# Second attention of a six-block kernel: q and k projected transposed, values for two heads at a time, the rotary exchange moved to DMA

## The chip, the cores and the metric

The kernel runs on one core of one Trainium2 chip. The metric is the device time of one execution in microseconds (us). A core has TensorE (PE, matrix products; its weight loads are listed as PEld), VectorE (DVE), ScalarE (ACT), GpSimd (POOL) and SyncE (SP, which here only issues DMAs). Each engine works through its own instructions in order and waits for the others at semaphores. Products write to eight PSUM banks of 128 partitions x 512 fp32 values.

## The reference, cut to what matters

Six blocks follow one another on x of 4 batches x 512 rows x 256 columns: a mixture of experts, a first attention, the mixture again, a sparse feed-forward block, the second attention, and the feed-forward block again. Only the second attention is touched by the change:

```python
def _L1_attn_ref(h, wq, bq, wk, bk, wv, bv, wo, bo, ln_g, ln_b):   # 16 heads of 128
    residual = h                                 # h = layernorm(x)
    mu = jnp.mean(h, axis=-1, keepdims=True)
    var = jnp.mean(jnp.square(h - mu), axis=-1, keepdims=True)
    x = (h - mu) * jax.lax.rsqrt(var + EPS) * ln_g + ln_b
    q = (x @ wq.T + bq).reshape(b, s, N_HEADS, D_K)
    k = (x @ wk.T + bk).reshape(b, s, N_HEADS, D_K)
    v = (x @ wv.T + bv).reshape(b, s, N_HEADS, D_K)
    q = rope(q)                                  # x * cos + x_rot * sin, the halves of 64 exchanged
    k = rope(k)
    attn = jnp.einsum('bihd,bjhd->bhij', q, k) * scale
    attn = jnp.where(causal[None, None], -jnp.inf, attn)
    attn = jax.nn.softmax(attn, axis=-1)
    o = jnp.einsum('bhij,bjhd->bihd', attn, v).reshape(b, s, N_HEADS * D_K)
    return o @ wo.T + bo + residual

x = x + _L1_attn_ref(_layernorm(x), ...)
```

## The kernel before, in words

Each block is one stage of the program; the second attention is `mha`. All products there are made of three: a value is split into a high part (fp32r) and a low part, and high x high, high x low and low x high are summed (`mm3`, lines 61 to 63).

The stage starts with its weights. The four matrices of 2 MB lie in memory as the reference has them, so each is loaded to `slot`, turned by TensorE in 128x128 pieces (`Turn`, L144), copied to the high part by ScalarE (L150) and subtracted to the low part by VectorE (L161). In the meantime VectorE makes the statistics of all 16 row tiles. Then the rows of batch 0 are normalized (`normal`, on VectorE) and turned to `xT` (`Turned`, L290 to L310).

The heads run in one order over 4 batches x 16 heads, written as a software pipeline: `step(n)` works on head n and prepares the next three. TensorE in a step turns the probabilities of head n (L1074), makes the scores of head n+1 (L61 to L63 on `kT` and `qT`, with the causal mask by L1035), multiplies the probabilities by the values (L1098), turns q and k of head n+2 (`turn_qk`, L1797), projects q, k and v of head n+3 in four row tiles (`project`, 24 products of 384 columns, and a bias product per tile, L1790) and projects head n out (`project_out`: split, 12 products, L61 to L63; or for the last four heads of a batch with weights kept whole, L1165). ScalarE evacuates: the projection to `raw` (L1874), the turned probabilities (L1082), exponentials (L1050), the output (L1109). GpSimd multiplies by the cosine and adds (L1930, L1932) and makes the low part of v (L1935). VectorE multiplies the exchanged halves by the sine (L1951), finds maxima (L1041), scales the probabilities (L1061) and makes low parts (L1088, L1143, L1955, L1958). There are no DMAs while the heads run.

The PSUM banks 2, 3 and 4 serve in turn for projected rows, turned q and k and turned probabilities, so each use waits until the one ahead is evacuated. At a change of batch the rows of the next one are normalized by VectorE in the step of head 12 (`normal`), turned by TensorE in that of head 13, and the projections follow.

## Time and profile before

| what | us |
|---|---|
| median of three runs (2437.67 to 2446.62) | 2446.02 |
| the profiled execution | 2439.19 |
| its span, first to last instruction | 2437.5 |
| TensorE busy, whole span | 2243.6 (92%) |
| VectorE busy | 1752.0 (72%) |
| ScalarE busy | 1285.2 (53%) |
| GpSimd busy | 883.4 (36%) |
| mean granted clock of TensorE, share of 2.4 GHz | 0.956 |

Busy time is counted over the whole program, so the shares are means over six stages with different limits. What a change in one stage does is read from that stage: from the distance between repeated instructions, from what each engine does in that stretch, and from what ended its waits. A row of the timeline gives the start, the duration, the engine, the line, the operation, what it writes and reads, and how many neighbouring instructions of that form were merged. Durations include the time to the last result, so neighbours on one engine overlap a little: the distance of their starts is what one costs the engine.

### The profile page before, as it was taken

The numbers are of one execution on the slowest core, as the hardware profiler recorded it, in microseconds if no ns is written. First come the engines' busy times: TensorE is split into PE (matmuls) and PEld (weight loads), VectorE is DVE, ScalarE is ACT, GpSimd is POOL, SyncE is SP. The second block draws the span as 40 slices with busy tenths as digits, with TensorE's granted clock in tenths as the row PEclk, the third lists the DMA queues.
The fourth block names the chain that finished last, engine by engine and source line by source line (L and its number), as shares of the span: only waits on it lengthen the run. The fifth ranks groups of instructions, "written<-read, shape, count | busy, mean of one in ns | idle before, by whom it ended". The sixth has DMA issues, their size and how long they took to land. (4 is left out here: it accounts for less than half of the span.)

```text
span 2437.5 us, 42358 instructions
## 1 busy us (share of the span) xinstructions
PE 2243.6 (92%) x14214; PEld 2051.8 (84%) x14214; DVE 1752.0 (72%) x3649; ACT 1285.2 (53%) x2998; POOL 883.4 (36%) x1090
## 2 busy tenths in 40 slices
PE   7999978999999979999889689999999999998796
PEld 6888767989898968888678679989989998997686
DVE  6544546888788877444588768878877887886785
ACT  4333256767676764332344456656655665664452
POOL 3100013323232313000044456656655665664344
PEclk9999888999999988999899889999999999999898
DMA  5000220000000001000200200000000000000001
GB/s 178 1 0 0 58 74 11 0 11 0 11 0 0 0 36 62 1 0 0 70 1 1 79 1 0 0 1 0 0 0 1 0 0 0 1 0 31 22 1 35
DMA packets 28545, 41.95 MB, mean 17 GB/s; under 512 B 10850, under 2 KB 25572, under 8 KB 26084
## 3 DMA queue, kind: packets, MB, share of 16 engines
q1 hardware_dynamic: 28452, 40.78, 5.0%
q8 instruction: 50, 0.82, 0.1%
q14 instruction: 43, 0.35, 0.0%
HBM read 35.01 MB, written 2.10 MB: 15 GB/s over the span
## 5 line engine op out<-in xcount | busy, mean ns | idle before, releaser
L1930 POOL TENSOR_TENSOR mha_raw<-mha_raw,mha_cos 128x256 f32<-128x256 f32 x256 | 202.2, 790 | 102.0 <-DVE mha_part L1951 102.0
L527 ACT ACTIVATE moe_silu<-bank 128x512 f32<-128x512 f32 x112 | 67.2, 600 | 322.2 <-PE bank L63 322.2
L608 DVE TENSOR_TENSOR moe_h<-moe_silu,bank 128x512 f32<-128x512 f32 x112 | 77.0, 688 | 199.2 <-ACT moe_silu L527 198.5
L1874 ACT ACTIVATE mha_raw<-bank 128x384 f32<-128x384 f32 x256 | 123.0, 491 | 161.1 <-PE bank L1790 101.2
L1932 POOL TENSOR_TENSOR mha_raw<-mha_raw,mha_part 128x256 f32<-128x256 f32 x256 | 199.2, 778 | 20.1
L1951 DVE TENSOR_TENSOR mha_part<-mha_raw,mha_sin 128x256 f32<-128x256 f32 x256 | 142.5, 574 | 77.2 <-ACT mha_raw L1874 76.4
L61 PE MATMUL bank<-mha_wqkv_hi,mha_xT_hi 128*128 (+1 forms) x512 | 180.6, 353 | 2.9 <-DVE mha_xT_lo L310 1.6
L1515 POOL TENSOR_TENSOR mla_q_sin<-mla_q,mla_sin 128x128 f32<-128x128 f32 x128 | 56.1, 459 | 349.5 <-ACT mla_q L1443 349.5
L61 PE MATMUL bank<-moe_xT_hi,moe_w_hi 128*128 128x512 f32 x448 | 180.7, 403 | 0.0
L62 PE MATMUL bank<-moe_xT_lo,moe_w_hi 128*128 128x512 f32 x448 | 179.5, 401 | 0.0
L63 PE MATMUL bank<-moe_xT_hi,moe_lo 128*128 128x512 f32 x448 | 178.2, 398 | 0.0
L63 PE MATMUL bank<-mha_wqkv_hi,mha_xT_lo 128*128 (+1 forms) x512 | 173.1, 338 | 0.0
L62 PE MATMUL bank<-mha_wqkv_lo,mha_xT_hi 128*128 (+1 forms) x512 | 173.0, 338 | 0.0
L1061 DVE TENSOR_SCALAR mha_core_p<-mha_core_p,mha_core_inv 128x512 f32<-128x512 f32 (+3 forms) x256 | 162.0, 653 | 6.8
L1050 ACT ACTIVATE mha_core_p<-bank,mha_core_neg_max 128x512 f32<-128x512 f32 (+3 forms) x256 | 134.7, 530 | 58.9 <-DVE mha_core_neg_max L1041 58.9
L1050 ACT ACTIVATE mla_core_p<-bank,mla_core_neg_max 128x512 f32<-128x512 f32 (+3 forms) x256 | 134.3, 527 | 49.6 <-DVE mla_core_neg_max L1041 49.6
L1088 DVE TENSOR_TENSOR mla_core_pT_lo<-bank,mla_core_pT_hi 128x384 fp32r<-128x384 f32 (+1 forms) x192 | 114.9, 599 | 61.0 <-ACT mla_core_pT_hi L1082 60.4
L1935 POOL TENSOR_TENSOR mha_v_lo<-mha_raw,mha_v_hi 128x512 fp32r<-128x512 f32 x64 | 82.5, 1289 | 203.4 <-ACT mha_v_hi L1879 203.4
L879 POOL TENSOR_TENSOR ffn_h_lo<-ffn_h,ffn_h_hi 128x512 fp32r<-128x512 f32 x64 | 102.4, 1630 | 133.9 <-ACT ffn_h_hi L833 133.9
L1082 ACT ACTIVATE mla_core_pT_hi<-bank 128x384 fp32r<-128x384 f32 (+1 forms) x192 | 101.0, 526 | 92.7 <-PE bank L1074 92.5
L61 PE MATMUL bank<-moe_w_hi,moe_h_hi 128*128 128x256 f32 x448 | 129.0, 288 | 5.2 <-DVE moe_h_lo L618 5.2
L1041 DVE TENSOR_REDUCE mla_core_neg_max<-bank 128x1 f32<-128x512 f32 (+3 forms) x256 | 118.5, 484 | 14.9 <-PE bank L1035 8.3
(321 smaller groups left out, 7952.8 us busy)
## 6 DMA issues: line engine op xcount, KB each, us to landing
moe_nat<-in_L_ffn_tiles SPq DMA_DIRECT2D x4, 1536.0 KB, 12.7
moe_nat<-in_L_ffn_tiles SPq DMA_DIRECT2D x4, 1152.0 KB, 9.7
mla_batch<-mla_down SPq DMA_DIRECT2D x4, 640.0 KB, 3.2
x<-in_L_attn_hidden_states SPq DMA_DIRECT2D x4, 512.0 KB, 8.2
mla_nat_o<-in_L_attn_w_o SPq DMA_DIRECT2D x1, 2048.0 KB, 10.4
ffn_nat_g<-in_L_ffn_w_gate SPq DMA_DIRECT2D x2, 1024.0 KB, 7.7
ffn_nat_u<-in_L_ffn_w_up SPq DMA_DIRECT2D x2, 1024.0 KB, 10.0
ffn_nat_d<-in_L_ffn_w_down SPq DMA_DIRECT2D x2, 1024.0 KB, 12.7
```

The lines of the kernel that those rows point to most:

```text
L61: pe.matmul(out, w[0], x[0], start=start, stop=False, skip_group_check=True)
L62: pe.matmul(out, w[0], x[1], start=False, stop=False, skip_group_check=True)
L63: return pe.matmul(out, w[1], x[0], start=False, stop=stop, skip_group_check=True)
L879: pool.tensor_tensor(hs[q][1][:, j, :], h[q][:, j, :], hs[q][0][:, j, :].bitcast(F32), ALU.subtract).then_inc(s_lo, 1)
L1041: last = dve.tensor_reduce(self.neg_max[:, i:i + 1], self.score(i), AX_X, ALU.max, negate=True)
L1050: last = act.activation(self.row(i), self.score(i), ACT.Exp, bias=self.neg_max[:, i:i + 1], scale=1.0, accum_out=self.sum[:, i:i + 1])
L1061: last = dve.tensor_scalar(self.row(i), self.row(i), self.inv[:, i:i + 1], None, ALU.mult)
L1088: dve.tensor_tensor(self.pT[1][:, col:col + width], self.turn_bank[part][:, 0:width], self.pT[0][:, col:col + width].bitcast(F32), ALU.sub ...
L1874: act.activation(raw[:, t, :], t_bank[t][:, 0:W3], ACT.Copy).then_inc(s_raw, 1)
L1930: pool.tensor_tensor(mine, mine, cos[:, t, :].unsqueeze(1).broadcast_to([P, 2, DK]), ALU.mult).then_inc(s_cos, 1)
L1932: pool.tensor_tensor(raw[:, t, 0:QK], raw[:, t, 0:QK], part[:, t, :], ALU.add).then_inc(s_qk, 1)
L1951: dve.tensor_tensor(four(part[:, t, :]), four(raw[:, t, 0:QK])[:, :, ::-1, :], table, ALU.mult).then_inc(s_sin, 1)
```

## The change

Weights are laid out by the host: for a pair of heads 8 columns of 256, with the four turned pieces of q and k, the values of both heads, and the output weights. Nothing is turned in the kernel any more. Five of eight pairs are loaded in the stage ahead, three at the start; pairs 0 and 1 are split into high and low part at the start, the other six by pieces of 128x896 within the steps of heads 0 to 11 of batch 0 (ScalarE the high part, VectorE the low part, both from SBUF). The output weights of odd heads stay whole.

q and k are projected transposed: weights are the stationary side, the 512 rows of the batch the moving one, six products of 512 columns each. The bias is added by ScalarE on evacuation to `raw`. The halves of a transposed head lie on different partitions, so SyncE copies `raw` to `swapped` with the partition halves exchanged, two DMAs of 128 KB for k and two for q. GpSimd multiplies `swapped` by the sine and adds, VectorE multiplies `raw` by the cosine in place, ScalarE and VectorE then make the high and low parts from `raw` in SBUF. The values are projected for two heads at a time, half of the rows in each step, as the last thing in TensorE's step; ScalarE and VectorE evacuate them at the end of their own step. The normalization of a batch is made by ScalarE in the step of head 12, with its factors worked out by VectorE and GpSimd ahead; VectorE then updates the residual (`keep`). The heads of a batch are written out instead of looped; batch 0, batches 1 and 2 (one loop) and batch 3 are three copies.

The core of the diff:

```diff
+        weights.hold(outer, "all", max(weights.size, following.size_ahead))
+        nat = weights.nat
+        w_hi, w_lo = sb("w_hi", [P, PAIRS, ODD_AT], F32R), weights.rounded("lo", [P, PAIRS, PAIR])
...
-            for i, m in enumerate("qkv"):
-                for k in range(KD):
-                    for g in range(0, H, 4):
-                        split = lambda x: x[:, k, :].rearrange("p (h m d) -> p h m d", h=H, m=3)[:, g:g + 4, i, :]
-                        groups.append(([(slot[i % 2][:, g + j, k * P:(k + 1) * P], j * P) for j in range(4)],
-                                       lambda bank: bank[:].rearrange("p (h d) -> p h d", h=4), *[split(x) for x in wqkv]))
...
+                with sp.Fori(0, B * H) as n:
+                    for i in range(2):
+                        sp.wait_ge(s_raw, n * 2 + i + 1)
+                        for (a0, a1), (b0, b1) in (HALVES, HALVES[::-1]):
+                            sp.dma_start(swapped[a0:a1, i, :], raw[b0:b1, i, :]).then_inc(s_swapped[i], 16)
...
+                def project(p, u, i):
+                    first = u % 2 * 2 * D + (1 - i) * D
+                    for k in range(KD):
+                        last = mm3(pe, qk_bank[i][:], [of_pair(y, p, first + k * P, P) for y in (w_hi, w_lo)], x.k(k), k == 0, k == KD - 1)
+                    last.then_inc(s_proj, 1)
+                def project_values(p, i):
+                    for t in range(2):
                         for k in range(KD):
-                            mm3(pe, t_bank[t][:, 0:W3], x.k(k, slice(t * P, (t + 1) * P)),
-                                [y[:, k, bass.ds(h * W3, W3)] for y in wqkv], k == 0, False)
-                        if t == 0:
-                            pe.wait_ge(s_chosen, n + 1)
-                        pe.matmul(t_bank[t][:, 0:QK], chosen[:], bqk[:], start=False, stop=True,
-                                  skip_group_check=True).then_inc(s_proj, 1)
-                def turn_qk(n):
-                    pe.wait_ge(s_qk, n * TB + TB)
-                    for i, bank in ((1, k_bank), (0, q_bank)):
-                        for t in range(TB):
-                            last = pe.transpose(bank[:, t * P:(t + 1) * P], raw[:, t, i * DK:(i + 1) * DK], c.ident[:])
-                        last.then_inc(s_turned, 1)
-                pe.wait_ge(s_norm, TB)
+                            last = mm3(pe, v_bank[:, t * D:(t + 1) * D], x.k(k, slice((2 * i + t) * P, (2 * i + t + 1) * P)),
+                                       [of_pair(y, p, V_AT + k * D, D) for y in (w_hi, w_lo)], t == 0 and k == 0, k == KD - 1)
+                    last.then_inc(s_v, 1)
...
                     def project_out():
-                        if tail is None:
-                            core.pe_project(pe, n, [at(y, h) for y in wo], b * SPLIT + h + 1)
+                        if u % 2 == 0:
+                            core.pe_project(pe, n, [of_pair(y, pair(0), O_AT, D) for y in (w_hi, w_lo)], b * PAIRS + pair(0) + 1)
                         else:
-                            core.pe_project(pe, n, [at(wo_last, h - SPLIT)], last=tail == H - 1)
-                    read(2)
-                    if left == 2:
-                        pe.wait_ge(s_qk_lo, n * 2 + 4)
+                            core.pe_project(pe, n, [of_pair(nat, pair(0), ODD_AT, D)], last=tail == H - 1)
...
+                    def next_values():
+                        if tail == H - 4:
+                            project_values(PAIRS - 1, 0)
+                            pe.wait_ge(s_v_lo, n + 3)
+                            project_values(PAIRS - 1, 1)
+                        elif tail != H - 3 and left > 2:
+                            project_values(pair(2), u % 2)
...
+                        pe.wait_ge(ln.done, b * TB + 2 * TB)
                         x.pe(pe, b + 1)
+                    elif left > 3:
+                        if first and tail is None:
+                            pe.wait_ge(s_w_lo, pair(3) * 2 + 2)
+                        project(pair(3), u + 3, 0)
                     if left > 1:
                         core.pe_scores(pe, n + 1, 2)
                     if boundary:
                         project_out()
                         pe.wait_ge(x.lo, b * KD + 2 * KD)
-                    if left > 2:
-                        turn_qk(n + 2)
-                    if tail is None:
-                        project(n + 3, h + 3, tiles=range(1))
-                    if not boundary:
-                        project_out()
-                    if tail is None:
-                        project(n + 3, h + 3, tiles=range(1, TB))
-                    elif left > 3:
-                        project(n + 3, (h + 3) % H)
+                        for i in range(2):
+                            project(0, 0, i)
+                        return
+                    if left > 3:
+                        project(pair(3), u + 3, 1)
+                    project_out()
+                    next_values()
...
+                def split(p, i):
+                    act.activation(piece_of(w_hi, p, i), piece_of(nat, p, i), ACT.Copy).then_inc(s_w_hi, 1)
+                def take_raw(n, head, earlier=True):
+                    for i in range(2):
+                        act.wait_ge(s_proj, n * 2 + i + 1)
+                        if earlier:
+                            act.wait_ge(s_qk_lo, n * 2 + i - 1)
+                        act.activation(raw[:, i, :], qk_bank[i][:], ACT.Identity, bias=bias_of[i][:, head:head + 1], scale=1.0).then_inc(s_raw, 1)
...
                 def take_qk(n):
-                    for i, (dst, bank, by) in enumerate(((kT, k_bank, scale), (qT, q_bank, 1.0))):
-                        act.wait_ge(s_turned, n * 2 + i + 1)
-                        act.activation(dst[0][:], bank[:], ACT.Copy, scale=by).then_inc(s_qk_hi, 1)
+                    for i, (dst, by) in enumerate(((kT, scale), (qT, 1.0))):
+                        act.wait_ge(s_rot, n * 2 + i + 1)
+                        act.activation(dst[0][:], raw[:, i, :], ACT.Copy, scale=by).then_inc(s_qk_hi, 1)
...
+                    if first and tail is None:
+                        split(pair(4), u % 2)
                     if left > 1:
                         core.act_exp(act, n + 1, 0)
...
                     if left > 2:
                         take_qk(n + 2)
-                        take_values(n + 2, u)
-                    if left > 1:
-                        core.act_exp(act, n + 1, 2)
                     if left > 3:
-                        take(n + 3)
-                all_heads(act, step)
+                        take_raw(n + 3, head(3))
+                    if tail == H - 4:
+                        take_values(n + 2, 1, 0)
+                        take_values(n + 3, 1, 1)
+                    elif tail != H - 3 and left > 2:
+                        take_values(n + 2, (u // 2 + 1) % 2, u % 2)
+                    if tail == H - 4 and not last:
+                        normal(b + 1, lambda t: at(c.x, (b + 1) * TB + t))
...
-                    for t in range(TB):
-                        mine = raw[:, t, 0:QK].rearrange("p (m d) -> p m d", m=2)
-                        pool.wait_ge(s_sin, n * TB + t + 1)
-                        pool.tensor_tensor(mine, mine, cos[:, t, :].unsqueeze(1).broadcast_to([P, 2, DK]), ALU.mult).then_inc(s_cos, 1)
-                        pool.wait_ge(s_cos, n * TB + t + 1)
-                        pool.tensor_tensor(raw[:, t, 0:QK], raw[:, t, 0:QK], part[:, t, :], ALU.add).then_inc(s_qk, 1)
-                    choose(h + 1)
-                    pool.wait_ge(s_v, n + 1)
-                    pool.tensor_tensor(v[u % 2][1][:], raw[:, :, QK:W3], v[u % 2][0][:].bitcast(F32), ALU.subtract).then_inc(s_v_lo, 1)
...
+                def turn(n):
+                    for i in range(2):
+                        pool.wait_ge(s_swapped[i], n * 32 + 32)
+                        pool.tensor_tensor(swapped[:, i, :], swapped[:, i, :], sin[:], ALU.mult).then_inc(s_sin, 1)
+                    for i in range(2):
+                        pool.wait_ge(s_sin, n * 2 + i + 1)
+                        pool.wait_ge(s_cos, n * 2 + i + 1)
+                        pool.tensor_tensor(raw[:, i, :], raw[:, i, :], swapped[:, i, :], ALU.add).then_inc(s_rot, 1)
...
+                def split(count, p, i):
+                    dve.wait_ge(s_w_hi, count + 1)
+                    dve.tensor_tensor(piece_of(w_lo, p, i), piece_of(nat, p, i), piece_of(w_hi, p, i).bitcast(F32),
+                                      ALU.subtract).then_inc(s_w_lo, 1)
+                def turn_by(n, i):
+                    dve.wait_ge(s_raw, n * 2 + i + 1)
+                    dve.wait_ge(s_swapped[i], n * 32 + 32)
+                    dve.tensor_tensor(raw[:, i, :], raw[:, i, :], cos[:], ALU.mult).then_inc(s_cos, 1)
...
+                    dve.tensor_tensor(qT[1][:], raw[:, 1, :], qT[0][:].bitcast(F32), ALU.subtract).then_inc(s_qk_lo, 1)
+                def low_values(job, of, i):
+                    dve.wait_ge(s_v_hi, job + 1)
+                    dve.tensor_tensor(v[of][1][:, 2 * i:2 * i + 2, :], v_bank[:].rearrange("p (t d) -> p t d", t=2),
+                                      v[of][0][:, 2 * i:2 * i + 2, :].bitcast(F32), ALU.subtract).then_inc(s_v_lo, 1)
...
                     core.dve_pT(dve, n, 0)
                     core.dve_pT(dve, n, 1)
+                    if left > 2:
+                        turn_by(n + 2, 0)
                     if left > 1:
                         core.dve_max(dve, n + 1, 0)
                     core.dve_pT(dve, n, 2)
+                    if left > 2:
+                        turn_by(n + 2, 1)
+                    if first and tail is None:
+                        split(n + 4, pair(4), u % 2)
                     if left > 1:
                         core.dve_max(dve, n + 1, 1)
                         core.dve_norm(dve, n + 1, 0)
...
+                    if tail == H - 4:
+                        low_values(n + 2, 1, 0)
+                        low_values(n + 3, 1, 1)
+                    elif tail != H - 3 and left > 2:
+                        low_values(n + 2, (u // 2 + 1) % 2, u % 2)
                     if tail == H - 4 and not last:
-                        normal(b + 1)
```

TensorE, within a step of a middle head, at the end of the product with the values. `mha_raw` holds the projected rows, `mha_kT` and `mha_qT` the turned k and q. Before:

```order
L1035 MATMUL bank<-causal_r,ident_r 128x128
L1794 REGISTER_ALU
L1797 MATMUL bank<-ident,mha_raw 128x128 x8
L61 ISA
L61 MATMUL bank<-mha_wqkv_hi,mha_xT_hi 128x384
L62 REGISTER_ALU
L62 MATMUL bank<-mha_wqkv_lo,mha_xT_hi 128x384
L63 MATMUL bank<-mha_wqkv_hi,mha_xT_lo 128x384
```

After, the same place; `mha_w_hi` and `mha_lo` are the two parts of a pair's weights:

```order
L63 MATMUL bank<-mha_xT_hi,mha_lo 128x512
L61 MATMUL bank<-mha_kT_hi,mha_qT_hi 128x256
L62 MATMUL bank<-mha_kT_lo,mha_qT_hi 128x256
L63 MATMUL bank<-mha_kT_hi,mha_qT_lo 128x256
L1020 MATMUL bank<-causal_r,ident_r 128x128
L61 MATMUL bank<-mha_xT_hi,mha_w_hi 128x512
L62 MATMUL bank<-mha_xT_lo,mha_w_hi 128x512
L63 MATMUL bank<-mha_xT_hi,mha_lo 128x512
L61 MATMUL bank<-mha_xT_hi,mha_w_hi 128x512
```

The eight transposes are gone, the products are 512 columns wide with the weights stationary, and k's projection stands ahead of the last scores, q's behind them.

VectorE, from the end of one step into the next. `mha_core_pT_lo` is the low part of the turned probabilities, `mha_part` the exchanged halves times the sine. Before:

```order
L1061 TENSOR_SCALAR mha_core_p<-mha_core_p,mha_core_inv 128x256
L1949 ISA
L1951 TENSOR_TENSOR mha_part<-mha_raw,mha_sin 128x256
L1949 REGISTER_ALU
L1951 TENSOR_TENSOR mha_part<-mha_raw,mha_sin 128x256
L1949 REGISTER_ALU
L1951 TENSOR_TENSOR mha_part<-mha_raw,mha_sin 128x256
L1949 REGISTER_ALU
L1951 TENSOR_TENSOR mha_part<-mha_raw,mha_sin 128x256
L1088 TENSOR_TENSOR mha_core_pT_lo<-bank,mha_core_pT_hi 128x384
L1088 TENSOR_TENSOR mha_core_pT_lo<-bank,mha_core_pT_hi 128x512
```

After, in a step of the first batch:

```order
L1046 TENSOR_SCALAR mha_core_p<-mha_core_p,mha_core_inv 128x256
L1977 TENSOR_TENSOR mha_v_lo<-bank,mha_v_hi 128x512
L1073 TENSOR_TENSOR mha_core_pT_lo<-bank,mha_core_pT_hi 128x384
L1073 TENSOR_TENSOR mha_core_pT_lo<-bank,mha_core_pT_hi 128x512
L1966 TENSOR_TENSOR mha_raw<-mha_raw,mha_cos 128x512
L1026 TENSOR_REDUCE mha_core_neg_max<-bank 128x1
L1073 TENSOR_TENSOR mha_core_pT_lo<-bank,mha_core_pT_hi 128x384
L1966 TENSOR_TENSOR mha_raw<-mha_raw,mha_cos 128x512
L1959 TENSOR_TENSOR mha_lo<-mha_nat_nat,mha_w_hi 128x896
L1026 TENSOR_REDUCE mha_core_neg_max<-bank 128x1 x2
```

The four sine products at the step's end are gone; the low part of the values stands there now, two cosine products between the evacuations, and in batch 0 the split of a weight piece (L1959) ahead of the second maximum.

GpSimd, one head. Before:

```order
L1930 TENSOR_TENSOR mha_raw<-mha_raw,mha_cos 128x256
L1932 TENSOR_TENSOR mha_raw<-mha_raw,mha_part 128x256
L1923 ISA
L1923 COPY mha_chosen<-mha_head_is 128x128
L1934 REGISTER_ALU
L1935 TENSOR_TENSOR mha_v_lo<-mha_raw,mha_v_hi 128x512
```

After:

```order
L1952 ISA
L1935 TENSOR_TENSOR mha_swapped<-mha_swapped,mha_sin 128x512 x2
L1937 ISA
L1939 TENSOR_TENSOR mha_raw<-mha_raw,mha_swapped 128x512
L1937 REGISTER_ALU
L1939 TENSOR_TENSOR mha_raw<-mha_raw,mha_swapped 128x512
L1952 REGISTER_ALU
L1952 COMPARE_AND_BRANCH
```

Eight products and sums of 256 columns, a copy and the values' low part became four operations of 512 columns, the first two of which wait for DMAs.

## Rows read from the trace of the kernel before

**Rows 1.** Stretches: length, busy us (instructions) of PE, PEld, DVE, ACT, POOL; PEclk; DMA.
```profile
1368.00:1400.00 32.00, 21.88 (x128) 19.41 (x128) 28.09 (x66) 18.18 (x32) 9.09 (x16) 0.80 0.50 150
1800.00:2000.00 200.00, 193.28 (x1301) 186.52 (x1300) 162.03 (x350) 119.36 (x295) 120.28 (x152) 0.98 0.00 0
```

**Rows 2.** Timeline of TensorE over one head: start, us, engine, line, operation.
```profile
1700.01 1.06 PE L1797 MATMUL bank<-ident,mha_raw 128*128 128x128 f32 x8
1700.82 0.42 PE L61 MATMUL bank<-mha_wqkv_hi,mha_xT_hi 128*128 x1
...
1701.95 0.28 PE L1790 MATMUL bank<-mha_bqk,mha_chosen 128*128 128x256 f32 x1
1702.07 0.27 PE L61 MATMUL bank<-mha_wo_hi,mha_core_oT_hi 128*128 x1
...
1703.49 0.34 PE L61 MATMUL bank<-mha_wqkv_hi,mha_xT_hi 128*128 x1
...
1706.99 0.93 PE L1074 MATMUL bank<-ident,mha_core_p 128*128 128x128 f32 x7
...
1711.20 0.34 PE L1098 MATMUL bank<-mha_core_pT_hi,mha_v_hi 128*128 128x384 f32 x1
...
1712.21 1.09 PE L1797 MATMUL bank<-ident,mha_raw 128*128 128x128 f32 x8
```

**Rows 3.** Timeline of VectorE and GpSimd in the same head.
```profile
1706.55 0.43 DVE L1951 TENSOR_TENSOR mha_part<-mha_raw,mha_sin 128x256 f32<-128x256 f32 x1 [0.67 <-ACT mha_raw L1874]
1707.72 0.83 DVE L1951 TENSOR_TENSOR mha_part<-mha_raw,mha_sin 128x256 f32<-128x256 f32 x1 [0.74 <-ACT mha_raw L1874]
1708.47 1.14 DVE L1088 TENSOR_TENSOR mha_core_pT_lo<-bank,mha_core_pT_hi 128x384 fp32r<-128x384 f32 x2
...
1710.13 0.54 DVE L1088 TENSOR_TENSOR mha_core_pT_lo<-bank,mha_core_pT_hi 128x384 fp32r<-128x384 f32 x1
...
1707.54 0.73 POOL L1930 TENSOR_TENSOR mha_raw<-mha_raw,mha_cos 128x256 f32<-128x256 f32 x1
```

**Rows 4.** Timeline: start of the stage, and of the feed-forward stage behind it.
```profile
1368.42 5.32 DVE L179 BATCH_NORM_STATS2 mha_ln_stats<-x 128x6 f32<-128x256 f32 x16 [11.32 <-PEq L2049]
1404.14 1.97 PE L290 MATMUL bank<-ident,mha_xn 128*128 128x128 f32 x8 [5.04 <-DVE mha_xn L1968]
1408.84 0.69 PE L61 MATMUL bank<-mha_wqkv_hi,mha_xT_hi 128*128 128x384 f32 x1 [1.58 <-DVE mha_xT_lo L310]
1437.50 0.93 PE L1074 MATMUL bank<-ident,mha_core_p 128*128 128x128 f32 x7
...
2248.70 1.41 DVE L244 BATCH_NORM_STATS2 ffn_ln_stats<-x 128x6 f32<-128x256 f32 x4 [1.00 <-PEq L2049]
2252.22 0.20 POOL L266 TENSOR_TENSOR ffn_ln_shift<-ffn_ln_mean,ffn_ln_rstd 128x4 f32<-128x4 f32 x1
```

**Rows 5.** Timeline at the first change of batch: output copies of heads 12 and 0.
```profile
1588.79 0.69 ACT L1109 ACTIVATE mha_core_oT_whole<-bank,mha_bv 128x512 f32<-128x512 f32 x1 [1.09 <-PE bank L1098]
1604.08 0.45 PE L1098 MATMUL bank<-mha_core_pT_hi,mha_v_hi 128*128 128x128 f32 x1 [4.80 <-DVE mha_core_pT_lo L1088]
1651.06 0.69 ACT L1109 ACTIVATE mha_core_oT_hi<-bank,mha_bv 128x512 fp32r<-128x512 f32 x1 [0.64 <-PE bank L1098]
```

**Rows 6.** Timeline: an output projection with whole weights.
```profile
1589.89 1.89 PE L1165 MATMUL bank<-mha_wo_last,mha_core_oT_whole 128*128 128x256 f32 x8
```

**Rows 7.** Groups, 1450 to 2200: count | busy us, mean ns | idle before.
```profile
L1935 POOL TENSOR_TENSOR mha_v_lo<-mha_raw,mha_v_hi 128x512 fp32r<-128x512 f32 x58 | 74.8, 1290 | 191.0 <-ACT mha_v_hi L1879 191.0
L1958 DVE TENSOR_TENSOR mha_qT_lo<-bank,mha_qT_hi 128x512 fp32r<-128x512 f32 x58 | 39.5, 681 | 0.0
```

**Rows 8.** DMAs from SBUF to SBUF: issues, KB, us to landing; an issue's ns.
```profile
mla_batch<-mla_down SPq DMA_DIRECT2D x4, 640.0 KB, 3.2
mla_wo_lo_hi<-mla_wo_hi SPq DMA_DIRECT2D x1, 1024.0 KB, 7.3
...
L1332 SPq DMA_DIRECT2D mla_batch<-mla_down x3: 486/491/523, 373.1 to 650.3; - x3
```

433 lines of the change are left out of this document (217 added, 216 removed).

## Prediction, made before the changed kernel ran

> **What bounds the kernel now.** I read the stretches first [rows 1], then one head on TensorE [rows 2], then the port that VectorE and GpSimd share [rows 3], then the start of the stage [rows 4]. The changed stage (line prefix mha) runs from 1368.42 [rows 4] to the last sum at about 2248. From 1800 to 2000 us TensorE is busy 193.3 of 200 us at a granted clock of 0.98, while VectorE has 162, ScalarE 119 and GpSimd 120 [rows 1]. So in the heads TensorE is the bound. One head is the distance between the transposes of q and k of neighbouring heads: 1712.21 - 1700.01 = 12.2 us [rows 2]. Two other places are not TensorE: the start, where it does 21.9 us of work in 32 at a clock of 0.80 [rows 1], and the three changes of batch. There the four heads from 1588.79 to 1651.06 take 62.3 us instead of 48.8, 13.5 us extra, of which 4.8 is one wait of TensorE [rows 5].
>
> **The change, part by part.**
>
> *TensorE in a head.* The eight transposes go: 1700.01 to the first product behind them at 1700.82, 0.81 us. The four bias products go at a pitch of 0.12 (1701.95 to 1702.07): 0.48. The projection itself was 24 products of 384 columns; 1703.49 to 1706.99 holds 18 of them and three bias products, so (3.50 - 0.36)/18 = 0.174 each, 4.18 us. Now it is 12 products of 512 columns, at 0.174 x 512/384 = 0.232, and 12 of 256 at 0.12: 4.22. It costs the same [rows 2]. The output projection without split takes 1.89 to its last end, some 1.6 of pitch against 12 x 0.12 = 1.44 [rows 6]; four heads more in sixteen use it, 0.04 per head. TensorE's own sum is 12.2 - 0.81 - 0.48 + 0.04 + 0.04 = 11.0 us, of which I keep 10.9, since the pitch of 256 columns is a rounded 0.12.
>
> *What comes late instead.* The values of the next pair are now the last thing in a step, and their evacuation stands ahead of the next head's work on VectorE. From the end of that projection: drain 0.16 (a product of 256 columns is 0.28 long at its pitch of 0.12), ScalarE's copy 0.60 (a copy with bias of the same size took 0.69 [rows 5]), VectorE's low part about 0.60 (0.68 [rows 7], less some overlap), then the two evacuations, a maximum and a third evacuation, which took 1708.47 to 1710.67 = 2.2 [rows 3], and new among them one cosine product, 0.60: 4.2 us with handoffs of 0.04. TensorE meanwhile does 1706.99 to 1711.20 = 4.2 [rows 2] before it needs the third evacuation. So the seam just closes, if the cosine product waits for nothing. But it does. Where VectorE's product of two SBUF operands starts alone it takes 0.43 for 256 columns (1706.55); started while GpSimd held a 0.73 us product (1707.54) it took 0.83 (1707.72) and ended 0.28 behind GpSimd's end [rows 3]. The later one waits for the whole instruction. The cosine product (VectorE) and the sine product (GpSimd) are released by the same DMA, GpSimd is idle then, and its product is 1.29 us long at 512 columns [rows 7]. Cost 0 to 1.3 a head; I take 0.55, as VectorE reaches the place near the middle of it.
>
> *The swap by DMA.* No row has a 128 KB copy. Nearest: 640 KB over 128 partitions lands in 3.2 us, 1024 KB over 64 partitions in 7.3; an issue takes 0.49 [rows 8]. If 128 partitions move at twice the rate of 64, the two rows give some 200 KB/us at 64 and a base of 1.6 to 2.0: 2.4 for one half copy, about 2.9 for the pair; bounds 2.0 and 7.3. The row buffer is single, so a head is also at least this loop: raw copy 0.69, pair 2.9, sine, sine, add, add 4 x 1.29 = 5.2, port waits 0.5, ScalarE's high part 0.65 (between the copy and the copy with bias), VectorE's low part 0.68, handoffs 0.3: 10.9, beneath the seam by little.
> By the Trainium skill (SBUF — State Buffer, "Can I just issue two DMAs to hit both halves?") two transfers on the two halves of the partitions serialize. An estimate by that page, 0.65 us per half at its 196 GB/s behind a fixed 2 us, puts the pair at 3.3 and the loop at 11.3, and with the q pair queued behind the k pair near 12: some 15 us less gain. No row of this trace has two such copies at once.
>
> *Sum for a head:* 10.9 + 0.1 + 0.55 = 11.55 us, 0.65 less than now. That holds for the 36 heads of batches 2 to 4 that are not at a change of batch: 36 x 0.65 = 23 us.
>
> *First batch.* Twelve heads also split a piece of 128x896: ScalarE about 0.95, hidden, since it has 40% idle. VectorE 0.15 + 896 x 1.03 ns = 1.07 (from 0.43 at 256 and 0.68 at 512 [rows 3, 7]), a product of two SBUF operands while GpSimd has four 1.29 us products to do, so it mostly finds the port taken and waits for the rest of one, about 0.9. It stands ahead of the second maximum, on which exponentials, raw copies and the next projection hang. So 13.55 a head; the first two heads have no swap under way and I give them 3 us more each. 12 x 13.55 + 6 - 12 x 12.2 = 22 us lost.
>
> *Start.* Now: 1368.42 to the first projection at 1408.84 (40.4), to the first probability transposes at 1437.50 (28.7) [rows 4]. The weight transposes and two of four weight loads in that stretch go. What remains is the normalization of one batch. The same code in the next stage has its shift ready 2252.42 - 2248.70 = 3.7 us from its start [rows 4]; the second variance and its root add about 2.3, ScalarE's four rows 2.1, transposes to the first projection 4.7 (1404.14 to 1408.84): 12.8. Behind that, two rounds of projection, swap, turning and splitting, 12 to 13 each: about 25. Gain 27.6 + 3.7 = 31.
>
> *Changes of batch.* The normalized rows come from ScalarE a head earlier, so the wait of 4.8 goes; the rest of the extra (8.7) I leave, against it stand two projections of values in one step. 62.3 - (46.2 + 8.1) = 8, three times 24. The last four heads I cost at nothing.
>
> Loads: three 1 MB pieces come at the stage's start beneath head 0 and are first split in the first batch; nothing waits, unless they took over 20 us.
>
> Total: 31 - 22 + 23 + 24 = 56 us. The profiled execution took 2439.2 (span 2437.5 and 1.7 around it), between the runs' 2437.7 and their median 2446.0. 2439 - 56 = **2383 us**.
>
> **Rivals.**
> 1. *VectorE is in time and TensorE's 10.9 is all.* For: 0.1 us is all the seam lacks without the port. Against: both products hang on one DMA. Heads 11.0 (36 x 1.2 = 43), first batch 11.6 with its 6 extra (+1), changes 26: 2439 - 101 = 2338.
> 2. *VectorE becomes the bound.* It is busy 162/200 x 12.2 = 9.9 a head [rows 1]; it loses four sine products (1.4 of pitch) and gains two cosine products (1.2), the values' low part (0.6) and loses a quarter of an output split (0.2): 10.1. Some seven of its operations need the shared port while GpSimd holds it 5.2 of 12 us; at 0.3 each that is 12.2, as now. Then only the start and the changes gain: 31 - 30 + 17: 2421.
> 3. *Slower: the swap is late.* If the pair lands later than about 4.3 us, the loop is over 12.8, and 64 x 0.6 eats the start and the changes; at the 7.3 of the other copy [rows 8] the loop is 15.3 and the time near 2439 + 64 x 3.1 - 40 = 2597. Against: that copy moves eight times the bytes, and the 640 KB one lands in 3.2.
> That TensorE's work does not shrink is excluded: the order of its instructions shows the transposes and bias products gone. TensorE's clock: 0.98 with 3% idle, 0.80 with 32% [rows 1]; a first batch with 20% idle may see 0.9, 12.1 us of work, still under 13.55.
>
> **How the numbers follow.** My case (2350 to 2410) 0.55; rival 1 0.15; rival 2 0.18; rival 3 0.07 with its milder forms near no change 0.05. The range takes in rival 1's end and nearly all of rival 2: 2338 to 2420. This kernel's measurement tells 0.5% (12 us) from no change. Faster by more: 0.55 + 0.15 + 0.18 = 0.88; within: 0.05; slower: 0.07.
>
> **What would show it.** Right: heads of 11.3 to 11.8 us in batches 2 to 4 with a wait of TensorE of about half a microsecond for VectorE's third evacuation; cosine products with a median near 1.0 instead of 0.68; first-batch heads near 13.5; the first projection 13 us into the stage; pairs landing within 3 us. Wrong: heads of 11.0 without that wait (rival 1), VectorE without idle time (rival 2), GpSimd's sine product waiting for DMA with everything else behind it (rival 3), or a first batch as short as the others.

## The result, and the profile after

The changed kernel takes 2424.41 us (median of six runs, 2417.12 to 2427.85); the kernel before on the same chips 2440.88 (2437.67 to 2446.62). The ratio is 0.9915, with an interval of 0.9900 to 0.9931: 16.5 us less by the medians, some 21 by the ratio, where 56 were forecast. The profiled execution took 2426.7, its span is 2424.6 us, 12.9 less than before.

The two stretches that answer to [rows 1], the columns as there; the stage now begins at 1381.84:

```profile
1382.00:1414.00 32.00, 16.30 (x60) 13.33 (x60) 15.46 (x34) 11.89 (x19) 9.56 (x9) 0.63 0.39 133
1800.00:2000.00 200.00, 187.23 (x1144) 163.25 (x1144) 152.08 (x335) 121.55 (x280) 93.56 (x65) 0.97 0.19 43
```

In the heads TensorE is busy for 6 us less of 200 and no other engine is near its limit. The start is thinner than before: TensorE is busy for 16.3 of 32 us (before: 21.9), at a lower granted clock (0.63, before 0.80).

An output copy is ScalarE's evacuation of one head's product with the values, so there is one per head, and the distances give the heads [rows 5]. Those of heads 0, 12, 16, 31, 32 and 63, from the timeline of ScalarE:

```profile
1439.44 0.69 ACT L1094 ACTIVATE mha_core_oT_hi<-bank,mha_columns 128x512 fp32r<-128x512 f32 x1 [0.73 <-PE bank L1083]
...
1607.03 0.69 ACT L1094 ACTIVATE mha_core_oT_hi<-bank,mha_columns 128x512 fp32r<-128x512 f32 x1 [0.54 <-PE bank L1083]
...
1661.98 0.69 ACT L1094 ACTIVATE mha_core_oT_hi<-bank,mha_columns 128x512 fp32r<-128x512 f32 x1 [0.54 <-PE bank L1083]
...
1844.02 0.69 ACT L1094 ACTIVATE mha_core_oT_whole<-bank,mha_columns 128x512 f32<-128x512 f32 x1 [0.54 <-PE bank L1083]
...
1862.51 0.69 ACT L1094 ACTIVATE mha_core_oT_hi<-bank,mha_columns 128x512 fp32r<-128x512 f32 x1 [1.80 <-PE bank L1083]
...
2231.38 0.69 ACT L1094 ACTIVATE mha_core_oT_whole<-bank,mha_columns 128x512 f32<-128x512 f32 x1 [1.95 <-PE bank L1083]
```

The first output copy comes 57.6 us after the stage's start (before: 74.1). The first batch takes 167.6 us from head 0 to head 12 (before: 146.3), the first change of batch 54.95 (before: 62.3). A middle head takes 11.50 to 11.99, mostly 11.53 (before: 12.12 to 12.28). One step sticks out: head 31 to head 32 took 18.49 us. The row of TensorE behind that copy, and the instruction packets in the DMA queues from 1844 to 1862 (packets, MB, share):

```profile
1855.59 1.75 PE L1059 MATMUL bank<-ident,mha_core_p 128*128 128x128 f32 x7 [3.64 <-issue]
```

```profile
q8 instruction: 4, 0.07, 1.6%
q14 instruction: 6, 0.05, 0.9%
```

TensorE stood still for 3.64 us for which no semaphore answers. This is where the loop over batches 1 and 2 jumps back over sixteen written-out heads. The kernel before writes out eight a batch, four of them in a loop of their own. Its loop over batches jumps back at the first two changes, and the steps there took 14.86 and 14.68; at the third, where the code goes straight on, the step took 13.37.

The start, from the timeline of TensorE and VectorE (answers to [rows 4]):

```profile
1395.52 0.79 PE L61 MATMUL bank<-mha_xT_hi,mha_w_hi 128*128 128x512 f32 x1 [1.65 <-DVE mha_xT_lo L294]
...
1404.12 1.78 DVE L1966 TENSOR_TENSOR mha_raw<-mha_raw,mha_cos 128x512 f32<-128x512 f32 x1 [1.28 <-DMA mha_swapped<-mha_raw]
1405.83 0.68 DVE L1977 TENSOR_TENSOR mha_v_lo<-bank,mha_v_hi 128x512 fp32r<-128x512 f32 x1
...
1406.56 0.58 PE L61 MATMUL bank<-mha_w_hi,mha_xT_hi 128*128 128x256 f32 x1 [5.05 <-DVE mha_v_lo L1977]
...
1414.21 1.40 DVE L228 BATCH_NORM_STATS2 mha_ln_stats<-x 128x6 f32<-128x256 f32 x4
...
1422.57 1.34 DVE L1026 TENSOR_REDUCE mha_core_neg_max<-bank 128x1 f32<-128x512 f32 x3
...
1424.12 0.58 PE L61 MATMUL bank<-mha_kT_hi,mha_qT_hi 128*128 128x256 f32 x1 [7.73 <-ACT mha_core_p L1035]
1432.49 0.55 PE L1059 MATMUL bank<-ident,mha_core_p 128*128 128x128 f32 x3 [2.36 <-ACT mha_raw L1866]
```

Two waits of TensorE stand out. For 5.05 us it wants the low part of the first values, which VectorE has behind two cosine products that wait for swap copies. For 7.73 it wants the first exponentials, which want a maximum; VectorE makes the row statistics of batches 2 to 4 first, from 1414.21 to 1422.5.

A step of the first batch, from the timeline of GpSimd, VectorE and TensorE:

```profile
1523.45 1.29 POOL L1935 TENSOR_TENSOR mha_swapped<-mha_swapped,mha_sin 128x512 f32<-128x512 f32 x1 [1.32 <-DMA mha_swapped<-mha_raw]
...
1523.67 1.63 DVE L1966 TENSOR_TENSOR mha_raw<-mha_raw,mha_cos 128x512 f32<-128x512 f32 x1
1525.22 2.17 DVE L1959 TENSOR_TENSOR mha_lo<-mha_nat_nat,mha_w_hi 128x896 fp32r<-128x896 f32 x1
1527.31 0.74 DVE L1026 TENSOR_REDUCE mha_core_neg_max<-bank 128x1 f32<-128x384 f32 x2
...
1529.85 0.39 PE L61 MATMUL bank<-mha_w_hi,mha_core_oT_hi 128*128 128x256 f32 x1 [1.98 <-DVE mha_core_oT_lo L1128]
```

The cosine product takes 1.63 where 0.68 is its time alone, the split of a weight piece 2.17 where 1.07 was worked out. Both wait for GpSimd's products and sums, one behind the other, ahead of the second maximum.

Groups (count, busy us, mean ns) of 1660 to 1800, then of 1450 to 1595, and what TensorE's weight loads wait for from 1665 to 1795 (us in total, times, longest):

```profile
L1966 DVE TENSOR_TENSOR mha_raw<-mha_raw,mha_cos 128x512 f32<-128x512 f32 x26 | 23.0, 886 | 0.6 <-DMA mha_swapped<-mha_raw 0.6
...
L1959 DVE TENSOR_TENSOR mha_lo<-mha_nat_nat,mha_w_hi 128x896 fp32r<-128x896 f32 x11 | 23.8, 2165 | 0.0
```

```profile
PEld bank L1083 <- DVE mha_core_pT_lo L1073: 7.1, 11, 0.9
```

```profile
mha_swapped<-mha_raw SPq DMA_DIRECT2D x48, 128.0 KB, 2.2
```

In a middle head the cosine products are late by 0.2 us on average, but unequally: in the twelve heads of that stretch the first one, which stands ahead of the third evacuation, takes 1.01 on average, 0.3 over its time alone, and the second, behind it, is late in one head only. TensorE's weight loads wait 0.65 each time for the third evacuation. A swap copy lands 2.2 us from its issue (last row, DMAs of 1660 to 1800); [rows 8] had 3.2 for 640 KB.

### The profile page after: what moved, and what is told of

The parts are those of the page before. It is cut to its first block and busy times, and to the rows that moved or that the text cites. A ratio compares the mean times of both kernels' runs of the same rounds, so it can differ in the third digit from the quotient of the medians.

```text
span 2424.6 us, 38738 instructions
## 1 busy us (share of the span) xinstructions
PE 2184.3 (90%) x13254; PEld 1922.2 (79%) x13254; DVE 1701.9 (70%) x3559; ACT 1267.7 (52%) x2870; POOL 770.9 (32%) x709
## 5 line engine op out<-in xcount | busy, mean ns | idle before, releaser
L1935 POOL TENSOR_TENSOR mha_swapped<-mha_swapped,mha_sin 128x512 f32<-128x512 f32 x128 | 184.9, 1451 | 392.5 <-DMA mha_swapped<-mha_raw 391.8
L1939 POOL TENSOR_TENSOR mha_raw<-mha_raw,mha_swapped 128x512 f32<-128x512 f32 x128 | 203.8, 1609 | 35.6 <-DVE mha_raw L1966 35.6
L1026 DVE TENSOR_REDUCE mha_core_neg_max<-bank 128x1 f32<-128x512 f32 (+3 forms) x256 | 117.9, 480 | 33.8 <-PE bank L1020 33.4
L1966 DVE TENSOR_TENSOR mha_raw<-mha_raw,mha_cos 128x512 f32<-128x512 f32 x128 | 122.2, 955 | 8.8 <-DMA mha_swapped<-mha_raw 8.8
L62 PE MATMUL bank<-moe_lo,moe_h_hi 128*128 128x256 f32 x448 | 127.3, 284 | 0.0
L63 PE MATMUL bank<-moe_w_hi,moe_h_lo 128*128 128x256 f32 x448 | 127.0, 283 | 0.0
L61 PE MATMUL bank<-mha_xT_hi,mha_w_hi 128*128 128x512 f32 x256 | 108.7, 425 | 15.2 <-DVE mha_lo L1959 10.5
L1067 ACT ACTIVATE mha_core_pT_hi<-bank 128x384 fp32r<-128x384 f32 (+1 forms) x192 | 94.4, 527 | 49.1 <-PE bank L1059 48.9
L1073 DVE TENSOR_TENSOR mha_core_pT_lo<-bank,mha_core_pT_hi 128x384 fp32r<-128x384 f32 (+1 forms) x192 | 108.9, 592 | 14.1 <-ACT mha_core_pT_hi L1067 13.6
```

The source lines that it names most:

```text
L61: pe.matmul(out, w[0], x[0], start=start, stop=False, skip_group_check=True)
L62: pe.matmul(out, w[0], x[1], start=False, stop=False, skip_group_check=True)
L63: return pe.matmul(out, w[1], x[0], start=False, stop=stop, skip_group_check=True)
L1026: last = dve.tensor_reduce(self.neg_max[:, i:i + 1], self.score(i), AX_X, ALU.max, negate=True)
L1067: act.activation(self.pT[0][:, col:col + width], self.turn_bank[part][:, 0:width], ACT.Copy).then_inc(self.pT_act, 1)
L1073: dve.tensor_tensor(self.pT[1][:, col:col + width], self.turn_bank[part][:, 0:width], self.pT[0][:, col:col + width].bitcast(F32), ALU.sub ...
```

## The experiments

All are edits of the changed kernel, except where the kernel before is named; the diffs show the core of each. "Start" is the time from the stage's first instruction to the first output copy, "the stage" that from its first instruction to the last output copy.

**The jump.** The two middle batches written out.

```diff
-    with eng.Fori(1, B - 1) as b:
+    for b in range(1, B - 1):
         batch(b, False, False)
```

> The two middle batches are written out one behind the other, so the loop over them, with its jump back at the end of the second batch, is gone; nothing else differs from the changed kernel. Theory (the jump): the step between the 31st and 32nd sums took 18.49 us against 12.86 and 12.84 at the other two changes of batch, with a pause of TensorE of 3.64 us that no semaphore explains, while instruction packets of queues q8 and q14 moved; it is the fetch of instructions behind the jump. Then that step falls to 12.8 to 13.0, 5.6 us less, and the total goes from 2424 to about 2419. Rival (the copies): the four swap copies fill the 16 DMA engines just there (share 0.89) and any fetch of instructions behind them is late, jump or not; then a longer straight program fetches as much, the pause stays at this or another change of batch, and the total stays at 2424 or rises.

2419.82 us (2416.76 to 2420.87). The step from head 31 to 32 fell to 12.85, and the whole change to 54.99 from 61.66: the pause belongs to the jump. But the stage took 849.8 us, as with the jump (849.6). The first batch came to 170.6 and the middle heads to 411.6 in sum (406.1 with the jump), 3.3 of it in one head and its successor, where the copies landed late:

```profile
2153.67 1.45 DVE L1966 TENSOR_TENSOR mha_raw<-mha_raw,mha_cos 128x512 f32<-128x512 f32 x1 [1.52 <-DMA mha_swapped<-mha_raw]
...
2156.24 0.44 PE L1083 MATMUL bank<-mha_core_pT_hi,mha_v_hi 128*128 128x384 f32 x1 [2.19 <-DVE mha_core_pT_lo L1073]
```

So the theory had the place right. The total of 2419, which it also named, is luck: the stage did not get shorter; in this profile it began 6.4 us earlier (1375.4). The pair of kernels at the end shows the gain.

**The values first.** VectorE's order at the start.

```diff
+                low_values(0, 0, 0)
                 for i in range(2):
                     turn_by(0, i)
-                for i in range(2):
-                    low_values(i, 0, i)
+                low_values(1, 0, 1)
```

> Only the start of the stage differs from the changed kernel: VectorE takes the low part of the first values ahead of the two cosine products of head 0, instead of behind them. Theory: at the start TensorE waited 5.05 us before the second projection of values (1401.5 to 1406.56) because the low part stood behind two products that wait for swap copies and for the port; with the new order that wait falls to about 1.5, everything behind it up to the first sum moves by 3 us, and the stage's start to the first sum goes from 57.6 to about 54.6; total 2421. Rival: the chain of head 0 from its swap to its scores is the later one (scores at 1414.35 waited for the low part of q, not for the projections), so the first sum stays at 57.6 from the start and the total at 2424.

2421.84 us (2416.86 to 2425.41), start 54.53, as expected: 3.1 less. The wait fell from 5.05 to 1.41, and a later one shows itself, head 0's scores for the low part of q:

```profile
1401.75 0.39 PE L61 MATMUL bank<-mha_w_hi,mha_xT_hi 128*128 128x256 f32 x1 [1.41 <-DVE mha_v_lo L1977]
1410.20 0.50 PE L61 MATMUL bank<-mha_kT_hi,mha_qT_hi 128*128 128x512 f32 x1 [3.99 <-DVE mha_qT_lo L1973]
```

The first batch took 170.3 this time (167.6 without the edit), so the stage did not get shorter (849.6), and the total of 2421 that was expected came by where the stage began.

**The statistics early.** Moved to VectorE's idle time ahead of the first swap, with GpSimd's part for batches 2 and 3.

```diff
+                for b in (1, 2):
+                    ln.dve_stats(dve, b, lambda t: c.x[:, t, :])
                 x.dve(dve, 0)
                 keep(0)
+                ln.dve_stats(dve, 3, lambda t: c.x[:, t, :])
+                for b in (1, 2):
+                    ln.dve_again(dve, b)
...
                 low_qk(0)
-                for b in range(1, B):
-                    ln.dve_stats(dve, b, lambda t: c.x[:, t, :])
```

> Only the start differs from the changed kernel: the row statistics of batches 2 to 4 on VectorE stand in its idle time before the first swap lands, instead of between head 0's low parts and its first maximum, and the short GpSimd work for batches 2 and 3 stands ahead of the first sine product. Theory: the statistics took 1414.21 to 1422.49 on VectorE, while head 0's scores were there at 1416; so the first maximum comes 7 us earlier, and the GpSimd and VectorE work for two batches between the first evacuations another 2; the first sum comes 8 to 9 us earlier from the stage's start (57.6 to 49), the total is 2415. Rival: the time is TensorE's half clock in that stretch (granted 0.50 to 0.57 around 1405 to 1430) and the next projection at 1425 to 1430 only becomes the new bound; then half of it, 4 us, and 2420.

2411.27 us (2402.95 to 2416.32). Start 50.33, 7.3 less, and the step from head 0 to head 1 took 12.53 instead of 16.70. The stage took 836.0, 13.6 less. The first maximum comes 32.7 us after the stage's start (40.7 without the edit), and TensorE's next long wait is for the evacuation of the projection of head 2:

```profile
1404.54 0.69 DVE L1026 TENSOR_REDUCE mha_core_neg_max<-bank 128x1 f32<-128x512 f32 x1 [1.12 <-PE bank L1020]
...
1415.07 1.96 PE L1059 MATMUL bank<-ident,mha_core_p 128*128 128x128 f32 x7 [5.20 <-ACT mha_raw L1866]
```

**The cosine product early.** It writes a tile of its own, `turned`, at the place of the normalized rows, at the end of the step before.

```diff
-                    dve.wait_ge(s_swapped[i], n * 32 + 32)
-                    dve.tensor_tensor(raw[:, i, :], raw[:, i, :], cos[:], ALU.mult).then_inc(s_cos, 1)
+                    dve.tensor_tensor(turned[:, i, :], raw[:, i, :], cos[:], ALU.mult).then_inc(s_cos, 1)
...
-                    if left > 2:
-                        turn_by(n + 2, 0)
...
+                    if left > 3 and tail != H - 4:
+                        for i in range(2):
+                            turn_by(n + 3, i)
```

> The cosine product goes to a tile of its own (the tile of the normalized rows, free in that time) and so need not wait for the swap; it stands at the end of the step before, where VectorE waits for the values, instead of between the evacuations. The last head of each batch keeps the old way. Theory (the seam): the heads of 11.53 us are TensorE's own 10.9 to 11.0 and half a microsecond of waiting for VectorE's third evacuation, which the cosine product (mean 0.95 us where 0.68 is its time alone) makes late. Then the middle heads fall to 10.9 to 11.1, 36 x 0.5 = 18 us, the first batch's heads by 0.5 to 1 each as well, 8 us; total about 2398. Rival (the loop): the single row buffer's chain of copy, swap, sine, sum and split is what sets 11.5; the early product takes only its own port waits out of that, heads stay at 11.3 to 11.5 and the total at 2415 to 2424. Rival (TensorE): 11.5 is TensorE's own work, heads stay at 11.5 and GpSimd and VectorE only wait longer.

2381.10 us (2377.56 to 2384.79), 43 us less than the changed kernel, 17 more than expected, and from another place. Middle heads fell to 11.28, not to 11.0; the first batch fell from 167.6 to 140.0, the start by 2.9. The steps into the next batch grew (15.66 where it was 12.87), as the output sums now stand behind the products. The stretches 1460 to 1560 and 1640 to 1770, then two groups of the first one:

```profile
1460.00:1560.00 100.00, 98.62 (x623) 87.64 (x622) 86.38 (x189) 70.43 (x159) 51.57 (x35) 1.00 0.19 45
1640.00:1770.00 130.00, 128.73 (x815) 115.86 (x814) 104.70 (x235) 83.25 (x196) 63.18 (x48) 1.00 0.20 47
```

```profile
L1966 DVE TENSOR_TENSOR mha_lo<-mha_nat_nat,mha_w_hi 128x896 fp32r<-128x896 f32 x9 | 12.8, 1417 | 0.0
...
L1975 DVE TENSOR_TENSOR mha_turned<-mha_raw,mha_cos 128x512 f32<-128x512 f32 x18 | 11.6, 685 | 0.0
```

No cosine product waits for the port any more (685 ns on average, its time alone), and the split takes 1.42 instead of 2.17, still in its place. TensorE is busy for 128.7 of 130 us in the middle heads, so it is the bound there, as theory said of the seam. The 11.28 alone would nearly fit the rival, the loop of the row buffer, which named 11.3; heads of 11.19 on average with the same loop, further down, exclude it.

**The split left out.** No subtraction on VectorE in the first batch; ScalarE writes zeros in its place, so this kernel leaves the low halves of twelve weight pieces out of what it computes.

```diff
+                    if first and tail is None:
+                        act.activation(piece_of(w_lo, pair(4), u % 2), piece_of(nat, pair(4), u % 2), ACT.Copy, scale=0.0).then_inc(s_w_lo, 1)
...
-                    if first and tail is None:
-                        split(n + 4, pair(4), u % 2)
```

> In the first batch VectorE's subtraction of a 128x896 piece is left out of each step; ScalarE writes zeros in its place ahead of the sum's copy, where it is idle, so the low halves of twelve pieces are missing from what is computed. Theory (the two together): the first batch is slow because the cosine product and the split stand one behind the other ahead of the second maximum, each with a port wait of about one microsecond; without the split the second maximum comes 2.1 us earlier and the heads fall from 13.85 to 11.6 to 11.9, the first batch from 167.6 to about 145, the total to 2402. Rival (the cosine alone): since moving only the cosine product took 27.6 us out of the first batch with the split still in place, the cosine is what counts, and without the split the heads stay over 12.8, the batch over 157 and the total over 2413. Rival (loading): the first batch is slow by ScalarE's own pieces; then it does not change at all.

2401.46 us (2401.04 to 2403.31); first batch 148.3 (145 expected), heads mostly 11.6 to 12.5. So either of the two taken out of that place gives most of the batch back: 27.6 us the cosine products, 19.3 the split. Each alone nearly fits ahead of the second maximum, and the two together do not.

**The swap in four.** Each copy cut in two by columns; the waits for them count to 64 a head instead of 32.

```diff
+                            for j in range(2):
+                                half = slice(j * S // 2, (j + 1) * S // 2)
-                            sp.dma_start(swapped[a0:a1, i, :], raw[b0:b1, i, :]).then_inc(s_swapped[i], 16)
+                                sp.dma_start(swapped[a0:a1, i, half], raw[b0:b1, i, half]).then_inc(s_swapped[i], 16)
```

> The changed kernel with each swap copy cut into two of half the columns, so four copies for k and four for q where there were two and two; the bytes are the same. Theory (issue): each issue takes SP about 0.6 us (four in 2.4), so the last copy of k lands about 1.2 us later and the last of q about 2.4 us; both cosine products wait on VectorE in order, the second maximum and third evacuation move with them, and a middle head grows from 11.53 by 1.0 to 2.5 us, to 12.5 to 14.0; total 2480 to 2580. Rival (slack): the loop of the row buffer has some 0.6 us to spare and the products are late by the port, not by the landing, so a head grows by under 0.7 and the total stays under 2470.

2515.01 us (2512.28 to 2518.76), slower than the kernel before (ratio 1.0298, 1.0277 to 1.0318). A middle head takes 12.9 on average (median 12.68). Waits and DMAs of 1700 to 1800:

```profile
DVE mha_raw L1968 <- DMA mha_swapped<-mha_raw: 11.9, 14, 2.0
```

```profile
mha_swapped<-mha_raw SPq DMA_DIRECT2D x61, 64.0 KB, 2.0
```

Half the bytes land only 0.2 us sooner, and there are twice as many copies to issue one after the other. The products that wait for the copies have less slack in the changed kernel than this delay.

**Combined.** The edits "values first", "statistics early" and "cosine product early" together, and at a batch's end the output sums ahead of the products.

```diff
                             dve.tensor_tensor(rows2, core.y_bank[i][:], rows2, ALU.add).then_inc(s_y, 1)
+                    ahead = left > 3 and tail != H - 4
+                    if ahead:
+                        turn_by(n + 3, 0)
+                        turn_by(n + 3, 1)
```

> The early cosine product, the values' low part first and the early statistics together, and at the end of each batch the output sums ahead of the cosine products. Theory: the parts add up, since they lie in different places: start 57.6 to about 46 us (3 and 8 less), first batch 140 to 138, changes of batch 2.5 less each than with the early product alone (there the sum waited 2.0 us of TensorE's time behind the two products, and the step was 15.66 instead of 12.86); total 2381 - 8 - 2 - 7 = 2364. Rival: at the start the three chains (swap, values, statistics) only take turns as the last one; then the start stays over 50 and the total over 2370.

2369.33 us (2367.89 to 2372.96): start 49.75, not 46, so at the start the chains do take turns as the last one; first batch 137.7; the steps at a batch's end back to 12.85, but for the jump. Head 0's scores and its first probability transposes:

```profile
1413.06 0.50 PE L61 MATMUL bank<-mha_kT_hi,mha_qT_hi 128*128 128x512 f32 x1 [4.52 <-DVE mha_qT_lo L1986]
1424.89 1.96 PE L1059 MATMUL bank<-ident,mha_core_p 128*128 128x128 f32 x7 [4.92 <-ACT mha_raw L1868]
```

The first projection began at 1396.67, so the first round, up to the scores, takes 16.4 us and the second 11.8; without the three edits they took 18.8 and 18.1. Then the product of q behind the values:

```diff
-                        turn_by(n + 3, 1)
...
                         low_values(n + 2, (u // 2 + 1) % 2, u % 2)
+                    if ahead:
+                        turn_by(n + 3, 1)
```

> As the combined kernel, with the cosine product of q behind the values' low part instead of ahead of it. Theory: in the 11.28 us heads TensorE waits 0.2 to 0.3 us for the values' low part ahead of its third group of transposes, because both products (1.29 us) stand before it; with one of them behind it that wait goes and a head takes 11.0, 48 x 0.25 = 12 us less than the combined kernel, about 2352. Rival: the product behind it makes the evacuations late, as the old place did, and the heads stay at 11.3 or rise to 11.5, 2364 to 2375.

2369.92 us (2364.37 to 2371.64), the same, 18 us over the expectation. The median of the middle heads is 11.05, as expected, but every second one takes 11.35 (mean 11.19, where the combined kernel has 11.28), and the first batch rose to 139.6. So each order where it is better:

```diff
+                    if ahead and first:
                         turn_by(n + 3, 1)
...
+                    if ahead and not first:
                         turn_by(n + 3, 1)
```

> The combined kernel with the cosine product of q behind the values' low part in batches 2 to 4 and ahead of it in the first batch, since the two orders gave 391.6 and 394.7 us over the 35 middle heads, but 139.6 and 137.7 over the first batch. Theory: each batch keeps the better of the two, the stage from its start to the last sum takes 794.7 - 2 = 793 us, and the total lies within 3 us of 2367. Rival: the order of one batch acts on the next and the heads are those of one kind only; then 795 and 2369.

2364.73 us (2362.10 to 2366.40); first batch 137.6, middle heads 391.5 in sum, stage 791.1. And this with the two middle batches written out:

> The same with the two middle batches written out one behind the other, so without the jump back at the end of the second batch. Theory: in seven kernels with that jump the step there took 18.2 to 19.2 us, in the one without it 12.85; so the step loses 6 us here too, the stage takes 787 us and the total is 2361. Rival: in the kernel without the jump the 3.4 us were lost elsewhere, where two swap copies landed late by 2 us in a head of 13.5; if straight code always pays so, the stage stays at 792 to 794 and the total at 2367.

2359.84 us (2357.47 to 2362.97), ratio to the kernel before 0.9658 (0.9639 to 0.9677). The change of batch with the jump took 59.67 in the kernel above and 54.33 here; the stage fell by 4.0 to 787.1. That is the best version found, 65 us under the changed kernel by the medians, some 63 by the ratios.

**Where the stage begins.** The kernel before, twice more.

> The kernel before, unchanged, for where its stages begin. In the one profile of it so far the changed stage began at 1368.4 us; in five profiles of kernels whose earlier stages are the changed kernel's, word for word the same code there, it began at 1371.8 to 1381.8 (mean 1378.2). Theory (scatter): the earlier stages differ from execution to execution by how long TensorE is granted half its clock in the first attention; then this profile lies anywhere from 1368 to 1382. Rival (a cost of the change): the change itself makes the earlier stages some 10 us longer, by where tiles or instructions come to lie; then this one begins at 1366 to 1370.

> The kernel before, unchanged, once more for where the changed stage begins: 1368.4 and 1376.7 in two profiles, against 1371.8 to 1383.0 (mean 1378.4) in eight profiles of kernels that differ from the changed one only inside the stage. Theory (scatter): it begins anywhere from 1368 to 1382. Rival (a cost of the change of some 6 us in the earlier stages): it begins at 1366 to 1374.

The first instruction of the stage in the two profiles:

```profile
1376.70 5.32 DVE L179 BATCH_NORM_STATS2 mha_ln_stats<-x 128x6 f32<-128x256 f32 x16 [12.07 <-PEq L2049]
```

```profile
1377.69 5.33 DVE L179 BATCH_NORM_STATS2 mha_ln_stats<-x 128x6 f32<-128x256 f32 x16 [11.35 <-PEq L2049]
```

With [rows 4] that is 1368.4, 1376.7 and 1377.7; the stage itself took 875.2, 872.8 and 871.0. The changed kernel and ten edits of it within the stage begin it at 1371.8 to 1383.0, 1377.8 on average. By the mean of the three profiles of before the change makes the stage 23.4 us shorter, while the whole kernels differ by 16.5 (medians) to 21 us (ratio); with the 0.7 gained behind the stage that leaves 3 to 8 us of late start that three profiles can't settle. So both kernels were cut off ahead of the changed stage, and tiles put back to where they lay.

```diff
-def build(nc, shapes, blocks=6, only=None):
+def build(nc, shapes, blocks=4, only=None):
```

> The kernel before, cut off behind its fourth block, so the second attention and the last block are left out of what is computed, and their weights are not loaded. It is the base for the next two. Its time should be near 1380 us, where the changed stage begins in the full kernel plus the storing of the rows.

> The changed kernel, cut off behind its fourth block in the same way. Its code up to there is that of the kernel before; a tile of 64 bytes is gone from the first attention and a constant of 512 bytes from all stages, so their tiles lie elsewhere. Theory (scatter): the median lies within 2 us of the kernel before cut off there. Rival (placement): where tiles lie makes TensorE's granted clock fall for longer in the first attention, and the median is 4 to 8 us more. Rival (length of the program or of the last stages): cut off, the two are equal within 2 us, but the full changed kernel keeps its late start whatever the placement (see the last of these runs).

```diff
+              if i < 4:
+                room.enter_context(nc.sbuf_tensor(f"room{i}", [2, P], F32))
```

> As the changed kernel cut off behind its fourth block, with the 64 and 512 bytes left free where they were used before, so that all tiles of these stages lie as in the kernel before. Theory (scatter): the same within 2 us as both others. Rival (placement): the same as the kernel before cut off there, 4 to 8 us less than the changed kernel cut off without this room.

> The full changed kernel with that room left free in the first four stages. Theory (scatter): total 2417 to 2428 with a median within 3 us of 2424, the stage begins anywhere from 1368 to 1383. Rival (placement): the stage begins at 1368 to 1377 and the median is 2416 to 2420.

Cut off, the kernel before takes 1387.27 us (1381.55 to 1388.48), the changed one 1389.38 (1388.77 to 1390.91), the one with the old placement 1389.17 (1382.34 to 1390.27). The first and the last each have runs at two levels, near 1382 and near 1389, with nothing between 1382.5 and 1387; the changed one showed only the upper level in five. The full kernel with the old placement takes 2420.44 (2410.94 to 2426.75), and its stage begins at 1379.5. By medians the changed kernel cut off takes 2.1 us more than the kernel before, by means of five 4.0; the old placement lies between, 0.2 under the changed kernel by medians and 2.7 by means. With two levels and five runs each, a cost of some 2 to 4 us, by placement or otherwise, is neither shown nor excluded.

Where the time goes can be read from the first statistics of the first attention and of the stage behind it, before and then after the change:

```profile
289.52 5.33 DVE L179 BATCH_NORM_STATS2 mla_ln_stats<-x 128x6 f32<-128x256 f32 x16 [0.93 <-PEq L2049]
907.90 1.34 DVE L244 BATCH_NORM_STATS2 moe_ln_stats<-x 128x6 f32<-128x256 f32 x4
```

```profile
289.38 5.32 DVE L178 BATCH_NORM_STATS2 mla_ln_stats<-x 128x6 f32<-128x256 f32 x16 [0.93 <-PEq L2093]
919.45 1.34 DVE L228 BATCH_NORM_STATS2 moe_ln_stats<-x 128x6 f32<-128x256 f32 x4
```

The first attention alone is 11.7 us longer. It takes 618.4, 624.1 and 626.3 us in the three profiles of the kernel before, and 621.2 to 630.8 in the changed kernel and its ten edits within the later stage, so the two ranges overlap. The stage just ahead of the changed one, beneath which its weights are loaded and which the cut-off kernels can't show, takes 175.6 to 177.8 us in all of them. So most of the 13.4 us is scatter of executions in the first attention.

## Why the prediction was wrong

By terms, in us of gain (measured between the profile of before and that of the changed kernel, by output copies; the step into head 60 stands with the last heads):

| term | forecast | measured |
|---|---|---|
| start, to the first output copy | 31 | 16.5 |
| first batch, heads 0 to 12 | -22 | -21.3 |
| middle heads | 23 | 20.7 |
| three changes of batch | 24 | 12.0 |
| last heads | 0 | -2.3 |
| the stage | 56 | 25.6 |
| the stages ahead of it | 0 | -13.4 |
| the stage behind it | 0 | 0.7 |

*Start: the step that failed most.* "What remains is the normalization of one batch" was right as far as the first projection, 13.7 us into the stage (12.8 forecast). "Two rounds, about 25" from there to the first probability transposes was not: 37.0. I had left out the statistics of the other three batches. Before they stood within the first instructions of the stage [rows 4]; the change puts them on VectorE between head 0's splits and its first maximum. Moving them gave 7.3 us to the first output copy and 4.2 in the step behind it. The low part of the values behind the two cosine products was not in the sum either; it gave 3.1 by itself. The two do not add up: with both and the early cosine product the start fell by 7.9 and the two rounds took 28.2. So the rounds forecast at 12 to 13 each are 16.4 and 11.8 once those queues are cleared; in the first TensorE still waits 4.5 us for the low part of q. From the transposes to the first output copy another 1.9 us went, which no term held (7.0, before 5.0).

*Changes of batch.* The 8 us are right for the first (7.3). The working leaves 8.7 of the extra and then adds 8.1 without saying why; with 8.7 the step comes to 54.9, and 54.95 was measured. The second lost its gain at the jump back (0.45), which no term spoke of; written out, it is 6.7 us shorter. For the third I took the first one's 62.3, but before it had only 60.8, as its last step, without a jump, took 13.37 in place of 14.86; after the change it took 56.54. The three are not alike.

*Middle heads.* 11.55 was forecast and 11.53 is what most of them take, by the seam that the prediction describes: TensorE waits for the third evacuation, and the cosine product ahead of it is longer than 0.68 by the port. Taking the products out showed it, and that TensorE's own sum is near 11.0 (10.9 forecast). That the number agrees to 0.02 is partly luck: the port makes that product late by 0.3, not 0.55, so the seam itself lacked more than the 0.1 forecast. A few heads of 11.8 to 12.0 make the difference in the sum.

*First batch.* The sum is right (167.6, 168.6 forecast), partly by luck: the first two heads took 29.5 instead of 33.1, the ten others 13.8 each instead of 13.55. The cause is nearly right: the split does wait for the port and makes the second maximum late, but only together with the cosine product, and with that moved the batch takes 140.0, 4.7 us over twelve middle heads of that kernel, 2.5 of it in head 0.

*Swap.* The k pair was estimated at 2.9 us: behind the step shown, the copy to the row buffer ended at 1531.76 and the sine product started at 1534.65, 2.9 us. The two rows that this rests on, solved as the text says, give a base of 1.3 us and 2.1 for one copy, not 1.6 to 2.0 and 2.4; 2.2 was measured. By the Trainium skill (SBUF — State Buffer, "Can I just issue two DMAs to hit both halves?") two transfers on the two halves serialize; the estimate by its figures was 3.3, 0.4 too much here. Whether the two copies serialize or are only issued 0.6 us apart (four issues in 2.39 us) no run here separates. Rival 3 started from 4.3 us of landing, which by its own loop gives 12.3 and not 12.8. The swap in four shows that a head grows when the copies land only 1 to 2 us later, without that margin, since the products wait in VectorE's order and not only in the loop.

*Rivals.* The total is close to rival 2's 2421, but not for its reason: heads are not 12.2, and VectorE is busy 152 of 200 us. Rival 1's heads of 11.0 are what every second head of the last kernels has.

*Last heads.* They were put at nothing and lost 2.3 us, 1.6 of it in the step from head 60 to head 61 (14.13, before 12.57), where the two projections of values stand one behind the other; that these are the reason is not shown.

*Signs.* Most that were named for right came true: heads of 11.53 with a wait of half a microsecond, first-batch heads near 13.8 (13.5 named), the first projection after 13.7 us, the k pair within 3. None of them looked at the start behind the first projection or at each change of batch, which is where the stage lost 26.5 of its missing 30.4 us.

*The stages ahead.* They were not in the sum; by the cut-off kernels that left out at most some 2 to 4 us. But the sum stood on one profile, whose stage began earliest of three executions of the same code, and the changed kernel's profile has a late one; a forecast against a single execution carries this scatter of some 9 us, and its range should have had it.

## What to carry to other kernels

Write down, for the first item of a pipeline, everything that each in-order engine has to do ahead of the operation that the others wait for: 13.6 of the 30.4 us that the stage missed were work off the critical path that the change put into a queue at the wrong place. An operation that has time to spare should not stand in an engine's queue ahead of the one that the bottleneck waits for: the cosine product waited for its DMA for only 0.6 us in twelve middle heads, but it and its wait for GpSimd stood ahead of the third evacuation. Giving it its own output so that it could go earlier was worth 43 us, more than twice the change itself. And a term that stands for several places (three changes of batch) has to be read at each of them.

## What was not expected of the hardware

A loop of sixteen written-out heads cost 5.3 to 6.7 us at its jump back, by the two pairs that differ in it alone (the step took 18.2 to 19.2 us in ten kernels with the jump, 12.85 and 12.95 in the two without), with instruction packets in the queues. In the kernel before, with eight written-out heads in the loop, the two steps with a jump took 14.7 to 15.0 us and the third, without one, 13.37, in each of three profiles; that the jump is the reason there is not shown. A copy of 128 KB between partitions lands in 2.2 us, one of 64 KB in 2.0. Executions of the same code reach the same stage up to 9 us apart (before) and 11 us (the edits), and the cut-off kernels show two levels some 7 us apart; TensorE's granted clock in the first attention goes with it, worked out from windows of 10 us between 280 and 520 us as 48, 55 and 58 us at half clock in the three profiles of before, in the order of their starts. That the clock is the cause is argued, not shown.
